# Probability products in groups of two steps beside the scores, with the first image's context transposes moved

## The diff under test

- pv of steps 0 and 1, 2 and 3, 4 and 5 are issued as three groups of two, behind scores m = 3 and 5 and at m = 7, with 8 probability buffers instead of 4. The PSUM bank holds head groups 0 and 1 side by side, and ScalarE copies both at once after its eleventh exponential, and group 2 at the end: two copies an image instead of three.
- The context transposes of image 0 move from before the scores of image 1 to behind its step 1.
- The gate product writes 128 columns of a block instead of 4 (zero weights behind the first 4).
- In the tokenizer TensorE computes 5 and 7 extra products of the identity (512 columns each) ahead of the steps x2T 0 and x0T 1,0. The 11 loads of constants are issued behind the store of step h 0,3,1 instead of ahead of all stores of tokens, and SyncE waits for them at the end.
- BESIDE hands out the steps of MLP and experts in other numbers.

```diff
--- before.py
+++ after.py
@@ -53,7 +53,8 @@
 LOW = 3 * P // 4
 NRAW = {"wide": 2, "tail": 3}
 HB = 4
-NPROB = 4
+WARM = {("x2T", 0): 5, ("x0T", 1, 0): 7}
+NPROB, NKEPT = 8, 4
 
 
 def first_pair(keep):
@@ -141,9 +142,9 @@
             out += beside("both", a, 0) if m == AFTER else []
             out += pair("score", a, 0, m - AFTER) if AFTER <= m < HP + AFTER else []
             out += [("negmax", a, 1)] * (m == NEG_AT)
-        out += beside("mid", a, 0) + [("ctx", a, 0, 0), ("ctx", a, 0, 1)]
+        out += beside("mid", a, 0)
         for m in range(HP):
-            out += pair("score", a, 1, m)
+            out += pair("score", a, 1, m) + [("ctx", a, 0, 0), ("ctx", a, 0, 1)] * (m == CTX_AT)
         out += [("ctx", a, 1, 0), ("ctx", a, 1, 1)] + beside("end", a, 0)
     return (out + [("ctxT", 0), ("ctxT", 1)] + beside("proj", 1, 0) + [("proj", 0), ("proj", 1)]
             + beside("over", 1, 0))
@@ -198,8 +199,8 @@
         for l in range(2):
             pieces.append(("wide", a["wqkv"][l, 0:P, :], keep["wq_h"][:, l, :], keep["wq_l"][:, l, :], 3 * E))
             pieces.append(("tail", a["wqkv"][l, P:E, :], keep["wq_c"][:, l, :], None, 3 * E))
-        pieces.append(("wide", a["gate_wT"][0:P, :], keep["gw_h"][:, :], keep["gw_l"][:, :], NEXP))
-        pieces.append(("tail", a["gate_wT"][P:E, :], keep["gw_c"][:, :], None, NEXP))
+        pieces.append(("wide", a["gate_wT"][0:P, :], keep["gw_h"][:, 0:NEXP], keep["gw_l"][:, 0:NEXP], NEXP))
+        pieces.append(("tail", a["gate_wT"][P:E, :], keep["gw_c"][:, 0:NEXP], None, NEXP))
         for e in range(NMLP):
             pieces.append(("wide", a["w1"][e, 0:P, :], keep["w1_h"][:, e, :], keep["w1_l"][:, e, :], HID))
             pieces.append(("tail", a["w1"][e, P:E, :], keep["w1_c"][:, e, :], None, HID))
@@ -259,6 +260,19 @@
 
         @block.sync
         def _(sp):
+            def constants():
+
+                for dst, src in ((keep["b1"][:, :], a["b1"]), (keep["gb"][:, :], a["gate_b"].partition_broadcast(P)),
+                                 (keep["ln_g1"][:, :], a["g1"].partition_broadcast(P)),
+                                 (keep["ln_b1"][:, :], a["be1"].partition_broadcast(P)),
+                                 (keep["ln_g3"][:, :], a["g3"].partition_broadcast(P)),
+                                 (keep["ln_b3"][:, :], a["be3"].partition_broadcast(P)),
+                                 (keep["ln_g4"][:, :], a["g4"].partition_broadcast(P)),
+                                 (keep["ln_b4"][:, :], a["be4"].partition_broadcast(P)),
+                                 (keep["ow_a"][:, :], a["owT"][0:P, :]), (keep["ow_c"][0:E2, :], a["owT"][P:E, :]),
+                                 (keep["tri"][:, :, :], a["tri"].partition_broadcast(P))):
+                    sp.dma_start(dst, src).then_inc(const_in, 16)
+
             sp.dma_start(idx2[:, :], a["idx2"]).then_inc(idx2_in, 16)
             sp.dma_start(idx1[:, :], a["idx1"]).then_inc(idx1_in, 16)
             sp.dma_start(idx0[:, :, :], a["idx0"]).then_inc(idx0_in, 16)
@@ -276,18 +290,7 @@
                     sp.wait_ge(rows_done, 2)
                     for dst, _, row in bias_rows:
                         sp.dma_start(dst[1:2].bitcast(F32), row).then_inc(row_out, 16)
-            for dst, src in ((keep["b1"][:, :], a["b1"]), (keep["gb"][:, :], a["gate_b"].partition_broadcast(P)),
-                             (keep["ln_g1"][:, :], a["g1"].partition_broadcast(P)),
-                             (keep["ln_b1"][:, :], a["be1"].partition_broadcast(P)),
-                             (keep["ln_g3"][:, :], a["g3"].partition_broadcast(P)),
-                             (keep["ln_b3"][:, :], a["be3"].partition_broadcast(P)),
-                             (keep["ln_g4"][:, :], a["g4"].partition_broadcast(P)),
-                             (keep["ln_b4"][:, :], a["be4"].partition_broadcast(P)),
-                             (keep["ow_a"][:, :], a["owT"][0:P, :]), (keep["ow_c"][0:E2, :], a["owT"][P:E, :]),
-                             (keep["tri"][:, :, :], a["tri"].partition_broadcast(P))):
-                sp.dma_start(dst, src).then_inc(const_in, 16)
             sp.wait_ge(row_out, 16 * len(bias_rows))
-            sp.wait_ge(const_in, 16 * 11)
             hd = const["h"][0:B * N, :].rearrange("(b half p) e -> half p b e", half=2, p=P)
             for step in h_steps:
                 _, half, c, j = step
@@ -295,6 +298,9 @@
                 sp.wait_ge(*read(step))
                 done = h0_out if (c, j) == (0, 0) else h_out[slotted.index(step) % HB]
                 sp.dma_start(hd[half][:, b:b + 2, :], h_home(step)).then_inc(done, 16)
+                if step == ("h", 0, 3, 1):
+                    constants()
+            sp.wait_ge(const_in, 16 * 11)
 
         @block.scalar
         def _(act):
@@ -371,11 +377,18 @@
             def needs(step):
                 pe.wait_ge(*read(step))
 
+            def keep_busy(o, times):
+
+                for _ in range(times):
+                    pe.matmul(o, ident[:, :], rhs, start=True, stop=True)
+
+            rhs = ident[:, :].unsqueeze(1).to_broadcast([P, 4, P])
             for step in steps:
                 kind, n = step[0], order[step]
                 o = bank[n % 8]
                 if n >= 8:
                     needs(steps[n - 8])
+                keep_busy(o[:, :].rearrange("p (k n) -> p k n", k=4), WARM.get(step, 0))
                 if kind == "x2T":
                     pe.wait_ge(gathered2, 16 * J2)
                     for k in range(4):
@@ -435,6 +448,8 @@
             dve.memset(keep["ow_c"][E2:P, :], 0.0)
             dve.memset(wb[:, :, :].rearrange("p l e -> p (l e)").bitcast(F32), 0.0).then_inc(zeroed, 1)
             dve.memset(y2T[:, :, :, :], 0.0)
+            for part in "hlc":
+                dve.memset(keep["gw_" + part][:, NEXP:].bitcast(F32), 0.0)
             for t in wf_all:
                 dve.memset(t[:, B * E:].bitcast(F32), 0.0)
             dve.memset(y1T[EMB:EMB + 1, :], 1.0).then_inc(zeroed, 1)
@@ -558,6 +573,9 @@
 
 AFTER = 1
 LATER = 2
+CTX_AT = 1
+PV_AT = {3: (0, 1), 5: (2, 3), 7: (4, 5)}
+COPY_AT = 10
 NEG_AT = HP + AFTER + LATER - 2
 BEHIND = 2
 NGEL = 3
@@ -569,12 +587,12 @@
 
 REST = 99
 BESIDE = [
-    ("start", 0, 2), ("parts", 0, 6), ("heads0", 0, 3), ("ready", 0, 1), ("max0", 0, 0), ("max0", 0, 0),
-    ("max0", 0, 3), ("max0", 0, 0), ("max0", 0, 2), ("max0", 0, 0), ("heads1", 0, 2), ("next", 0, 2),
-    ("both", 0, 3), ("mid", 0, 2), ("end", 0, 4), ("start", 1, 0), ("chain1", 1, 4), ("chain2", 1, 3),
-    ("parts", 1, 2), ("heads0", 1, 0), ("ready", 1, 0), ("max0", 1, 0), ("max0", 1, 0), ("max0", 1, 0),
-    ("max0", 1, 1), ("max0", 1, 0), ("max0", 1, 0), ("heads1", 1, 0), ("next", 1, 1), ("both", 1, 0),
-    ("mid", 1, 3), ("end", 1, 1), ("proj", 1, 2), ("over", 1, REST),
+    ("start", 0, 2), ("parts", 0, 3), ("heads0", 0, 6), ("ready", 0, 1), ("max0", 0, 1), ("max0", 0, 0),
+    ("max0", 0, 3), ("max0", 0, 0), ("max0", 0, 2), ("max0", 0, 0), ("heads1", 0, 1), ("next", 0, 2),
+    ("both", 0, 0), ("mid", 0, 3), ("end", 0, 6), ("start", 1, 0), ("chain1", 1, 4), ("chain2", 1, 4),
+    ("parts", 1, 2), ("heads0", 1, 1), ("ready", 1, 0), ("max0", 1, 0), ("max0", 1, 0), ("max0", 1, 1),
+    ("max0", 1, 0), ("max0", 1, 0), ("max0", 1, 0), ("heads1", 1, 0), ("next", 1, 0), ("both", 1, 0),
+    ("mid", 1, 2), ("end", 1, 1), ("proj", 1, 2), ("over", 1, REST),
 ]
 
 
@@ -643,7 +661,8 @@
         kT = [sb(f"kT{b}", [P, HP, N], F32R) for b in range(2)]
         qT = [sb(f"qT{b}", [P, HP, 2, N], F32R) for b in range(2)]
         v = sb("v", [P, 2, 2, H, 2 * D])
-        prob = keep["prob"]
+        more_prob = sb("more_prob", [P, NPROB - NKEPT, 2, N])
+        prob = lambda n: keep["prob"][:, n] if n < NKEPT else more_prob[:, n - NKEPT]
         cT = sb("cT", [P, 3 * N])
         mx = sb("mx", [P, 2, 2, HP])
         ms = sb("ms", [P, 2, 2, 2, HP], F32R)
@@ -654,7 +673,7 @@
         mv4, yn4, hv4, tn4 = sb("mv4", [P, NBLK, 2]), *(sb(name, [P, NBLK]) for name in ("yn4", "hv4", "tn4"))
 
 
-        spare = prob[:, :, :, :].rearrange("p a b n -> p (a b n)")
+        spare = keep["prob"][:, :, :, :].rearrange("p a b n -> p (a b n)")
         fresh = first_pair(keep)
         ctxT = [spare[:, 2 * T:3 * T], spare[:, 3 * T:4 * T]]
         lg, ex = sb("lg", [P, NBLK, NEXP]), sb("ex", [P, NBLK, NEXP])
@@ -685,7 +704,7 @@
         PER = dict(ln_chain=CHAIN * 4, ln4_chain=12, ln_pool=8 * NEWTON, ln_affine=2, ln4_affine=2,
                    ln_out=4, ln4_out=2, y_sum=NBLK, h_sum=1,
                    res=2, u_copy=1, hi_copy=4, fhi_copy=4, qk_hi=8, neg_hi=4, neg_done=4, pv_done=24,
-                   cbank_read=12, rs_done=8, 
+                   cbank_read=8, rs_done=8, 
                    down_done=NTILE, acc_read=PAIR * NMLP, gate_chain=12, gate_exp=1)
         S = {name: sem(name) for name in PER}
         block = ctx.enter_context(nc.Block())
@@ -938,14 +957,13 @@
                 name = ("score", a, b, n)
```

(47 more changed lines are left out.)

## What the kernel has to compute

```python
h = tok(x, ...)                                  # gather, three levels, interpolation, fuse
h = h + attn(layernorm(h))                       # layer 0: y = x + softmax(q k^T / 4) v, layernorm
# layer 1, inside h = h + ffn(layernorm(h)):
hn = _ln(x, ln1_g, ln1_b)
q, k, v = split(hn @ in_w.T + in_b)
x = x + softmax(q k^T / 4) v @ out_w.T + out_b
x = x + gelu(x @ mlp_w1 + mlp_b1) @ mlp_w2 + mlp_b2
xm = _ln(x, ln2_g, ln2_b)
comb = softmax of the top 2 of (xm @ gate_w.T + gate_b)
for e in range(4):
    moe_out += comb[..., e:e+1] * (gelu(xm @ exp_w1[e] + exp_b1[e]) @ exp_w2[e] + exp_b2[e])
return x + moe_out
```

## The kernel as it stood

| what | value |
|---|---|
| median of 3 runs | 1618.23 us (1617.84 to 1620.44) |
| profiled execution | 1619.4 us, span 1617.3 us |
| TensorE matmul busy | 1375.5 us (85% of the span) |
| ScalarE busy | 837.7 us (52%) |
| VectorE busy | 800.8 us (50%) |
| chain that ended last | PE 50%, DVE 19%, issue 16%, ACT 7% |
| mean granted TensorE clock | 0.946 |
| granted clock, 60 to 70 and 70 to 80 us | 0.98 and 0.51 |
| PE busy between 320 and 520 us | 178.6 of 200 us |

### One profiled run, no edit

How to read it: one execution, slowest core, us unless ns; L and a number is a source line. 1 busy time by engine, 2 the same in 40 slices (tenths; PEclk the granted TensorE clock), 3 DMA queues, 4 the chain that set the end, 5 groups by cost and what they waited for, 6 DMA issues and landing times.

```text
span 1617.3 us, 28553 instructions
## 1 busy us (share of the span) xinstructions
PE 1375.5 (85%) x9640; PEld 1163.8 (72%) x9640; DVE 800.8 (50%) x2361; ACT 837.7 (52%) x1736; POOL 134.3 (8%) x309
## 2 busy tenths in 40 slices
PE   5874788989898988989898888989899888989789
PEld 3462568686877778686887778686887768686789
DVE  6665625473455535373455634374465634374311
ACT  3544454647464654637455563737455563737322
POOL 7420001000100001000100001000100001000000
PEclk8897888999999998999999998999999999999889
DMA  5530000000000000000000000000000000000000
GB/s 130 133 128 2 1 12 12 2 6 12 7 12 6 3 17 12 2 6 12 7 12 7 2 18 3 11 6 12 7 11 7 2 18 2 12 6 8 10 1 11
DMA packets 25470, 27.69 MB, mean 17 GB/s; under 512 B 3537, under 2 KB 22898, under 8 KB 25173
## 3 DMA queue, kind: packets, MB, share of 16 engines
q1 hardware_dynamic: 23206, 22.64, 4.9%
q0 software_dynamic: 1568, 2.36, 0.7%
q10 hardware_dynamic: 526, 0.54, 0.1%
HBM read 18.44 MB, written 6.68 MB: 16 GB/s over the span
## 4 chain that ended last, share of the span: by engine, by line
PE 50%; DVE 19%; issue 16%; ACT 7%; POOL 2%; DVEq 0%; DMA 0%; POOLq 0%; ACTq 0%; SPq 0%; PEldq 0%
PE mlp_bank L1449 11%; PE ring L1390 6%; PE ctx_bank L1405 6%; PE ring L1368 4%; PE ring L1352 4%; DVE mx L1116 4%; PE ring L1431 3%; PE ring L1435 2%; PE ring L1434 2%; PE ring L1432 2%; PE ring L1433 2%; ACT keep_prob L941 2%; DVE keep_st L1041 2%; DVE y L1060 1%; ACT L873 1%
## 5 line engine op out<-in xcount | busy, mean ns | idle before, releaser
L959 ACT ACTIVATE gel<-ring,keep_b 128x256 f32<-128x256 f32 x480 | 201.6, 471 | 401.7 <-PE ring L1435 401.3
L1449 PE MATMUL mlp_bank<-keep_w,gel 128*128 128x192 f32 x1920 | 360.2, 333 | 0.0
L1449 PEld LDWEIGHTS mlp_bank<-keep_w,gel 128*128 128x128 f32 x1920 | 324.4, 196 | 0.0
L1116 DVE TENSOR_REDUCE mx<-ring 128x2 f32<-128x512 f32 x384 | 240.8, 683 | 74.2 <-PE ring L1368 73.6
L941 ACT ACTIVATE keep_prob<-ring 128x512 f32<-128x512 f32 x384 | 204.2, 600 | 38.4 <-PE ctx_bank L1405 25.8
L1431 PE MATMUL ring<-xh,keep_w_h 128*128 128x256 f32 x480 | 162.2, 338 | 11.2 <-DVE xcl L1093 10.2
L1368 PE MATMUL ring<-kT,qT 128*128 128x256 f32 x768 | 136.4, 312 | 36.3 <-DVE qT L1109 15.5
L1368 PEld LDWEIGHTS ring<-kT,qT 128*128 128x128 f32 x768 | 109.2, 201 | 68.1 <-issue 31.1
L1390 PE MATMUL ring<-qT,kT 128*128 128x512 f32 x384 | 138.7, 442 | 8.6 <-ACT keep_prob L941 4.2
L1405 PE MATMUL ctx_bank<-keep_prob,v 128*32 128x256 f32 x1536 | 122.7, 391 | 24.6 <-ACT cT L947 19.3
L1435 PE MATMUL ring<-xcl,keep_w_c 128*128 128x256 f32 x480 | 137.9, 287 | 0.0
(11 more groups left out here) (225 smaller groups left out, 2207.4 us busy)
## 6 DMA issues: line engine op xcount, KB each, us to landing
h<-h_tokens SPq DMA_DIRECT2D x8, 384.0 KB, 3.4
keep_prob<-h_tokens SPq DMA_DIRECT2D x8, 384.0 KB, 3.4
out<-x SPq DMA_DIRECT2D x16, 192.0 KB, 2.0
keep_w<-in_w SPq DMA_DIRECT2D x1, 2880.0 KB, 10.0
h_tokens<-keep_hout SPq DMA_DIRECT2D x14, 192.0 KB, 2.1
raw<-in_w SPq DMA_DIRECT2D x5, 384.0 KB, 3.1
rawc<-in_w SPq DMA_DIRECT2D x10, 192.0 KB, 4.2
qT<-msT SPq DMA_DIRECT2D x64, 12.0 KB
```

Source lines behind the costliest of these rows:

```text
L959: ins = act.activation(gel[:, c % NGEL, q], slot(i, name)[:, q * N:(q + 1) * N], ACT.Gelu, bias=keep["b1"][:, m:m + 1])
L1116: dve.tensor_reduce(mx[:, n // HP, n % 2, n % HP // 2 * 2:n % HP // 2 * 2 + 2], slot(i, name)[:, :].rearrange("p (g n) -> p g n", g=2), AX ...
L1449: mm = pe.matmul(o[:, k * E:(k + 1) * E], gel[:, c % NGEL, q, k * P:(k + 1) * P], keep["w2"][:, e, m * E:(m + 1) * E], start=False, stop=( ...
```

## On the chip

The edit saved 2.6% of the run time.

The changed kernel takes 1575.14 us (median of 4; before 1618.03 us in the same comparison): ratio 0.9737, 95% interval 0.9706 to 0.9768.

The account below looks back on a forecast made before the run. TensorE was taken to bound the loop, busy 178.6 of 200 us. Terms 11 + 4 + 2 + 4 + 4 + 2 = 27 us, lowered to 23 us for possible ScalarE waits, gave 1595 us, range 1578 to 1611 us.

Parts of the forecast that it names:

- The groups of two: Attention loop: each alternation less saves about 0.06 us on scores and as much on products; about 11 us over 32 images.
- The wait for the copy to cT: Products in the loop: a tenth to a half of their 19.3 us wait should go, put at 4 us.
- The table of the MLP steps: Layer norms: BESIDE puts more steps around them; 4 us of the 20 us spread over seven turns come back.
- The wider gate products: Gate: its wider products were taken as nothing.
- The tokenizer: Tokenizer: stores ahead of constants save about 4 us; extra products may lift the 0.51 clock at 70 to 80 us, 2 us.
- The moved context transposes of image 0: Attention: mostly had two or three MLP steps in front already; 2 us, mainly in the first pair.

## Looking back

### Why the prediction was wrong

The direction was right and the size was not: about 43 us less instead of 23 us. The main cause of the result is that TensorE, which sets the pace of the loop, spends less time on the same work: 32.7 of the 35.9 us won in six turns of the loop (from the first transposes of the second pair to those of the last) are its busy time. The steps that failed are the ones that priced this: the forecast counted waits and alternations, and put nothing down for the granted clock in the loop.

The busy time can be split. It is an estimate that rests on one assumption, that at half clock the same work takes twice as long, as eight products of the MLP did (2.31 and 1.17 us). Half of the time at half clock is then what the clock cost: 37.3 us in the six turns before and 21.2 us after. Taken off the busy time, this leaves 939.0 to 939.8 us in the three kernels without groups of products (the kernel before, and it with the new table or with eight buffers alone), and 922.3 to 923.7 us in the five with groups. So about 16 us of the 32.7 us are the grouping and about 16 us the clock.

Three parts of the change gave the gain, each of about the same size in a kernel of its own.

**The groups of two: forecast 11 us over the whole kernel, measured 13.3 us in six turns, which is 18 us if scaled to all eight passes (13.3 x 8 / 6).** With the groups alone, added to the kernel before, TensorE was busy 12.0 us less in six turns, and the products went from 122.7 to 103.5 us busy over the whole span. The term was mis-sized: I had priced an alternation at 0.06 us on the scores and 0.06 us on the products. Two steps of products take 1.00 us in a row and 2 x 0.57 = 1.14 us apart, so 0.14 us for each of the 96 merges. The scores' busy time fell from 138.7 to 129.2 us, at most 0.10 us a merge, as busy times overlap where one kind follows the other. By all of TensorE's busy time a merge is worth 0.17 us (12.0 us over the 72 merges of the six turns), and 0.23 us in the estimate above (16.4 us over 72), for the half clock was longer in that kernel; the forecast had 0.12 us. The Trainium skill, TensorEngine Tiling (Array Packing), Key Properties, says that changing the tiling mode drains TensorE. The trace agrees in so far as each change costs time: the products fill 128x32 tiles and the scores the full array, and a group of two has one change in and one out where two single steps have two of each. That it was the grouping and not the extra buffers was shown by eight buffers alone: 1621.81 us, no gain (ratio 1.0029), products at 122.7 us as before.

**The wait for the copy to cT: forecast 4 us less, measured none.** It was 19.3 us before and is 21.0 us after. There are as many waits as before (32), each behind a copy of 512 columns (0.59 us) instead of 256 (0.37 us).

**The table of the MLP steps: forecast 4 us, measured 16 us alone.** The table alone in the kernel before gave 1603.70 us, and 13.8 us in six turns. I had subtracted waits and nothing else, and too little of them. TensorE's wait for the layer norm ahead of the transposes fell by 18.4 us and that ahead of the experts by 11.3 us, and two others opened by 26.5 us; in six turns 8.0 us of idle time went. The other 5.9 us are busy time, at 10.7 us of half clock a turn instead of 12.4 us. Part of the half clock had stood behind the wait for the layer norm: before, the products behind a wait of 2.90 us start 0.21 us apart in four of the six turns; with the wait at 0.26 us they start 0.11 to 0.12 us apart. That the wait alone brought it is not shown, as in the kernel with the groups alone a wait as long was followed by full clock in all six turns.

**The wider gate products: forecast nothing, measured 12.5 us in six turns.** This is the step that failed most. The forecast took them as nothing and gave no reason. For the 20 products themselves that is right, 2.2 us at 4 and at 128 columns, but not for what follows them. With the gate at 4 columns a stretch of 3.4 us at a granted clock of about 0.5 (1.2 GHz) followed in every turn of the changed kernel, although TensorE was busy without a break ahead of it (3.10 of 3.10 us); with 128 columns the clock stayed at 1.00 (2.4 GHz). In the kernel before, the same narrow products had the stretch behind them in four of seven turns. By the medians, the changed kernel with the narrow gate took 1591.69 us, and 1576.04 us with the wide gate and the old tokenizer. The Trainium skill, TensorE: Matmul & The Clock Gate, Part 1: The HAM clock gate, says that activity releases the throttle. The trace agrees only in so far as the clock fell behind the narrow products and not behind the wide ones; TensorE's busy share in the profile was 100% ahead of both and does not tell them apart.

**The tokenizer: forecast 6 us, measured none.** Both mechanisms worked as forecast at first: token stores 10.6 us earlier, ScalarE's weights done at 64.05 us instead of 71.5 us. But the constants moved from ahead of the last gather to beside it, which was issued 1.6 us later and took 6.0 us instead of 2.5 us; its rows came at 69.35 us instead of 64.28 us, so TensorE became the one that waited. With the old order put back in the changed kernel they came at 64.51 us, and the time was the same (1576.04 us). The extra products did not keep the clock up where it counted: behind them TensorE stood idle for 3.47 us, and between 70 and 80 us the granted clock was 0.56, 0.51 before. Whether the late rows come from the constants, from the token stores beside them or from the extra products was not separated.

**The moved context transposes of image 0: forecast 2 us, mainly in the first pair, measured none.** With them put back ahead of the scores, six turns took 1063.09 us instead of 1063.26 us: the MLP steps in front of them had covered the copy already. In the first pair the wait for the copy did fall from 4.6 to 2.1 us, but the scores, now earlier, waited 4.4 us for the transfer of their maxima (msT into qT), and the first pair was no shorter (137.7 to 139.4 us with the move, 136.1 us without it in the changed kernel).

The three parts sum to 13.8 + 13.3 + 12.5 = 39.6 us in six turns, where the whole change gave 35.9 us. What does not add up is idle time: the table alone saves 8.0 us of it, the groups alone 1.2 us and the wide gate none, and the whole change 3.2 us, while the busy time saved sums to 30.4 us against 32.7 us. The moved transposes belong to this difference, as putting them back took 6.7 us of idle time out again. The wide gate was tried only by taking it out of the changed kernel, not by adding it alone to the kernel before; what it is worth there is open.

The misses went both ways. The terms for the copy, the tokenizer and the transposes, 12 us together, did not come, and the three others gave more than their 15 us; that the forecast is off by no more than 20 us is in part luck.

### What to carry to other kernels

Where one engine is busy for most of a loop, read also what its instructions take and at which granted clock, and not its waits alone: of 35.9 us won here in six turns, 3.2 us were idle time. Put the same kind of matmul together when two kinds with different tiles alternate, and look for short stretches of matmuls with very few columns; widening them with zeros cost nothing here and gave back 2.1 us a turn. Read the granted clock in every turn, since a stretch that one turn has the next may lack. A load that is moved off one wait lands beside another transfer: look at which one that is, since here the gather's rows came 5 us later and the gain was lost.

### What was not expected of the hardware

- The granted clock fell to half behind 20 gate products with 4 columns each, though TensorE shows no idle time among them, in 28 of 35 turns over five kernels, and stayed at full speed behind the same 20 with 128 columns in all 21 turns of three kernels.
- A wait of 2.9 us of TensorE was followed by half clock in four of six turns of one kernel and in none of six of another.
- A matmul with 4 columns and one with 128 columns start at the same distance, 0.11 us, in this sequence with a weight load for each.
- A switch between the products' 128x32 tiles and the scores' full array costs time that neither shows as idle: two steps of products take 1.00 us together and 1.14 us apart.
